# Full 128-wide blocks for the row transposes and the dt products of a fused patch-embedding, scan and expert layer

**Trace summary.** The page is one execution under the profiler, slowest core; times in us unless marked ns, Lnnn a source line. Parts: engine busy times, 40 slices in busy tenths (PEclk is TensorE's granted clock), DMA queues, the critical chain, the costliest instruction groups (busy, mean ns, idle before and its releaser), DMA issues.

```text
span 553.1 us, 12044 instructions; the slowest of 8 cores (551.7 to 553.9 us)
## 1 busy us (share of the span) xinstructions
PE 496.1 (90%) x4272; PEld 359.0 (65%) x4272; DVE 461.9 (83%) x1142; ACT 348.6 (63%) x801; POOL 269.6 (49%) x262
## 2 busy tenths in 40 slices
PE   1866587789979999999999999999999999997996
PEld 1844444656657776777678667876687667775664
DVE  2849967879698999898989899989988998976763
ACT  2147657567745877677676876687666767844431
POOL 8556456214652665346733764275415533572422
PEclk9959758979989999999999999999999999999999
DMA  8675120000000300040004000300010000000100
GB/s 226 225 183 128 36 85 1 23 1 2 1 1 13 118 1 1 4 128 2 1 1 130 2 2 1 94 37 2 2 44 2 2 1 29 16 3 0 52 2 25
DMA packets 7483, 22.51 MB, mean 41 GB/s; under 512 B 960, under 2 KB 1280, under 8 KB 7424
## 3 DMA queue, kind: packets, MB, share of 16 engines
q1 hardware_dynamic: 7424, 21.75, 13.3%
HBM read 16.88 MB, written 2.41 MB: 35 GB/s over the span
## 4 chain that ended last, share of the span: by engine, by line
PE 43%; DVE 32%; issue 12%; POOL 6%; ACT 5%; DVEq 1%; POOLq 0%; ACTq 0%
DVE conv L1056 5%; PE mix L1372 3%; DVE ft L1265 3%; DVE fh L1275 3%; DVE acc L1289 3%; PE down L1637 3%; DVE wgt L1117 2%; DVE sp L1018 2%; PE down L1639 2%; PE down L1638 2%; PE gate L1617 2%; POOL pat_lo L532 2%; PE mix L1378 2%; PE mix L1405 2%; PE gate L1621 2%
## 5 line engine op out<-in xcount | busy, mean ns | idle before, releaser
L604 POOL TENSOR_TENSOR fh_lo<-fh,fh_hi 128x384 f16<-128x384 f32 (+1 forms) x96 | 94.6, 987 | 88.7 <-ACT fh_hi L813 88.5
L806 ACT ACTIVATE ft<-gate 128x384 f32<-128x384 f32 (+1 forms) x96 | 47.3, 494 | 48.6 <-PE gate L1621 48.2
L1637 PE MATMUL down<-down_hi,fh_hi 128*128 128x192 f16 (+1 forms) x300 | 74.1, 247 | 3.4 <-DVE acc L1289 1.9
L1639 PE MATMUL down<-down_hi,fh_lo 128*128 128x192 f16 (+1 forms) x300 | 73.8, 246 | 0.0
L1638 PE MATMUL down<-down_lo,fh_hi 128*128 128x192 f16 (+1 forms) x300 | 73.7, 246 | 0.0
L1056 DVE SCALAR_TENSOR_TENSOR conv<-xpad,cols,conv 128x392 f32<-128x392 f32 x96 | 67.7, 706 | 2.3
L1265 DVE SCALAR_TENSOR_TENSOR ft<-ft,gate 128x384 f32<-128x384 f32 (+1 forms) x96 | 53.3, 555 | 17.8 <-ACT ft L806 17.5
L813 ACT ACTIVATE fh_hi<-fh 128x384 f16<-128x384 f32 (+1 forms) x96 | 50.6, 527 | 18.7 <-DVE fh L1275 16.4
L1275 DVE TENSOR_TENSOR fh<-ft,up 128x384 f32<-128x384 f32 (+1 forms) x96 | 53.3, 555 | 1.7
L782 ACT ACTIVATE decay<-mix,ncum 98x196 f32<-98x196 f32 x96 | 40.4, 421 | 10.3 <-PE mix L1500 7.8
L1117 DVE SCALAR_TENSOR_TENSOR wgt<-decay,gm 98x588 f32<-98x588 f32 x48 | 39.4, 832 | 1.0 <-ACT decay L783 0.9
(11 more groups left out here) (293 smaller groups left out, 1633.8 us busy)
## 6 DMA issues: line engine op xcount, KB each, us to landing
patches<-in_patches SPq DMA_DIRECT2D x16, 576.0 KB, 6.9
out<-acc SPq DMA_DIRECT2D x8, 288.0 KB, 2.1
acc<-h SPq DMA_DIRECT2D x7, 288.0 KB, 2.4
ft<-in_experts_gate SPq DMA_DIRECT2D x2, 384.0 KB, 3.3
fh<-in_experts_up SPq DMA_DIRECT2D x2, 384.0 KB, 3.9
conv<-in_tok_w SPq DMA_DIRECT2D x1, 576.0 KB, 4.0
y<-in_out_weights SPq DMA_DIRECT2D x1, 576.0 KB, 12.9
zb<-in_w SPq DMA_DIRECT2D x1, 547.0 KB, 9.9
```

The costliest lines, as they stand in the source:

```text
L604: gp.tensor_tensor(fh_lo[:, e % 2, k, c], fh[:, (t - 1) % 2, c], fh_hi[:, e % 2, k, c], ALU.subtract).then_inc(flo_ready.sem, 1)
L806: A(ft[:, t % 2, c], gate_ps[t % 2][:, c], ACT.Tanh, scale=0.5).then_inc(ft_ready.sem, 1)
L1637: M(out, hi, down_hi[:, w], start=(k == 0), stop=False, skip_group_check=True)
L1639: ins = M(out, lo, down_hi[:, w], start=False, stop=(k == NF - 1), skip_group_check=True)
```

**Timings so far.**

| quantity | before |
|---|---|
| time, median of 2 runs | 556.31 us (556.1 to 556.53) |
| profiled execution: its time / span of its slowest core | 556.05 us / 553.9 us |
| TensorE matmul busy | 496.1 us (90%), 4272 instructions |
| TensorE weight load busy | 359.0 us (65%), 4272 instructions |
| VectorE busy | 461.9 us (83%) |
| ScalarE busy | 348.6 us (63%) |
| GpSimd busy | 269.6 us (49%) |
| GpSimd fill of a 128 x 8 float32 tensor, in the prologue | 0.1 us |
| chain of waits, by engine | TensorE 43%, VectorE 32%, issue 12%, GpSimd 6%, ScalarE 5% |

**Computes.**

```python
h  = patches @ W.T + b + pos                       # 768 -> 192
x  = layernorm(layernorm(h)) * ln_w + ln_b         # transposed in "ta", "tb"
z, xBC, dt = split(x @ in_proj_w, (384, 512, 6))   # dt: 6 heads
xBC = silu(causal_conv4(xBC));  dt = softplus(dt + dt_bias)
y  = selective_scan(x_heads, dt, -exp(A_log), B, C) + D * x_heads
y  = rmsnorm(y * silu(z)) * rms_w @ out_proj_w
h  = h + layernorm(h) + (y * sigmoid(x @ gate_w + gate_b)) @ out_w + out_b
f  = layernorm(h)                                  # transposed in "t2a", "t2b"
h  = h + shared_expert(f) + sum over the best 2 of 3 routed experts
```

**Patch.** The buffers of normed rows get 64 more columns and the transposed inputs 30 more (T_WIDE = 422), filled with zeros by GpSimd at the start. Every row transpose takes weights 128 columns wide; in tb and t2b the columns behind the 64 wanted ones belong to the next tile or to the zero columns, and land in rows of PSUM that nobody reads. The block of left-over tokens in ta and tb is transposed with all 128 rows instead of 64. The dt products take 128 tokens from the start of each half image instead of 98 and write 128 rows of PSUM, of which 98 are read.

```diff
 TILES = T // H
+T_WIDE = T - H + 128
 KA, KB = 128, 64
...
-CONSTS = 21
+CONSTS = 24
...
         base = sb("base", [128, TILES, MODEL])
-        rows1 = sb("rows", [128, TILES, MODEL])
-        rows2 = sb("rows2", [128, TILES, MODEL])
+        rows1_all, rows2_all = sb("rows", [128, TILES * MODEL + KB]), sb("rows2", [128, TILES * MODEL + KB])
+        rows1, rows2 = (x[:, 0:TILES * MODEL].rearrange("p (j n) -> p j n", j=TILES) for x in (rows1_all, rows2_all))
         stats, small = sb("stats", [128, TILES, 6]), sb("small", [128, 6, TILES])
         roots2_in, roots2 = sb("roots2_in", [128, TILES]), sb("roots2", [128, TILES])
-        xa_hi, xa_lo, xb_hl = sb("xa_hi", [KA, T], F16), sb("xa_lo", [KA, T], F16), sb("xb_hl", [128, T], F16)
+        xa_hi, xa_lo, xb_hl = sb("xa_hi", [KA, T_WIDE], F16), sb("xa_lo", [KA, T_WIDE], F16), sb("xb_hl", [128, T_WIDE], F16)
         dt_raw = sb("dt_raw", [H, TILES, HEADS])
...
                 gp.memset(tensor[:, FULL, :], 0.0).then_inc(rests_zero, 1)
+            for tail in (rows1_all[:, TILES * MODEL:], rows2_all[:, FULL * MODEL:]):
+                gp.memset(tail, 0.0).then_inc(rests_zero, 1)
             pool.wait_ge(s_const, len(fills))
...
             gp.memset(fb_up[0:KB, :], 0.0).then_inc(s_const, 1)
+            pool.wait_ge(s_const, CONSTS - 3)
+            for tail in (xa_hi[:, T:T_WIDE], xa_lo[:, T:T_WIDE], xb_hl[:, T:T_WIDE]):
+                gp.memset(tail, 0.0).then_inc(s_const, 1)
             pool.wait_ge(s_const, CONSTS)
...
                     act.wait_ge(full.sem("gb", g - 1), full.at("gb", g - 1))
-                hi_a(g, "ta", xa_hi[:, :], hi_ready)
+                hi_a(g, "ta", xa_hi[:, 0:T], hi_ready)
-                hi_a(g, "tb", xb_hl[0:KB, :], hi_ready)
+                hi_a(g, "tb", xb_hl[0:KB, 0:T], hi_ready)
...
                 if g == 0 and s:
-                    dve.wait_ge(rests_zero, 2)
+                    dve.wait_ge(rests_zero, 4)
                     dve.wait_ge(rest_full, 1)
...
                 dve.wait_ge(hi_ready.sem, hi_ready.at(g, 1))
-                V.tensor_tensor(xa_lo[:, :], mix("ta", g)[0:KA, 0:T], xa_hi[:, :],
+                V.tensor_tensor(xa_lo[:, 0:T], mix("ta", g)[0:KA, 0:T], xa_hi[:, 0:T],
                                 ALU.subtract).then_inc(emptied.sem("ta", g), 1)
                 dve.wait_ge(hi_ready.sem, hi_ready.at(g, 2))
-                V.tensor_tensor(xb_hl[KB:128, :], mix("tb", g)[0:KB, 0:T], xb_hl[0:KB, :],
+                V.tensor_tensor(xb_hl[KB:128, 0:T], mix("tb", g)[0:KB, 0:T], xb_hl[0:KB, 0:T],
                                 ALU.subtract).then_inc(emptied.sem("tb", g), 1)
...
                 if g == GROUPS - 1:
-                    dve.wait_ge(rests_zero, 2)
+                    dve.wait_ge(rests_zero, 4)
                 n = late_tiles(g)
...
                     pe.wait_ge(s_const, CONSTS)
+                    pe.wait_ge(rests_zero, 4)
                 for u in units:
                         pe.wait_ge(emptied.sem(u, g), emptied.at(u, g) - 1)
+                flat = rows1_all if src is rows1 else rows2_all
                 for u, c, width in zip(units, (0, KA), (KA, KB)):
                         t = MAIN - g * REST
-                        nc.tensor.transpose(mix(u, g)[0:width, t:t + RESTS], src[0:RESTS, FULL, c:c + width], ident[0:RESTS, 0:RESTS])
+                        nc.tensor.transpose(mix(u, g)[:, t:t + 128], flat[:, FULL * MODEL + c:FULL * MODEL + c + 128], ident[:, :])
                     for j in range(FULL if src is rows1 else late_tiles(g)):
                         m = ROWS[j]
-                        ins = nc.tensor.transpose(mix(u, g)[0:width, j * 128:j * 128 + m], src[0:m, j, c:c + width],
+                        ins = nc.tensor.transpose(mix(u, g)[:, j * 128:j * 128 + m], flat[0:m, j * MODEL + c:j * MODEL + c + 128],
                                                   ident[0:m, 0:m])
...
                 for j in range(TILES):
-                    t = slice(j * H, (j + 1) * H)
-                    ins = five_rows(mix(u, g)[0:H, j * HEADS:(j + 1) * HEADS],
+                    t = slice(j * H, j * H + 128)
+                    ins = five_rows(mix(u, g)[:, j * HEADS:(j + 1) * HEADS],
                                     (w1a_hi[:, c], w1a_lo[:, c], w1b_hi[:, c], w1b_lo[:, c]), xa_hi[:, t], xa_lo[:, t], xb_hl[:, t], True)
...
                 five(mix(u, g)[0:width, 0:T], w1a_hi[:, cols], w1a_lo[:, cols], w1b_hi[:, cols], w1b_lo[:, cols],
-                            xa_hi[:, :], xa_lo[:, :], xb_hl[:, :]).then_inc(full.sem(u, g), 1)
+                            xa_hi[:, 0:T], xa_lo[:, 0:T], xb_hl[:, 0:T]).then_inc(full.sem(u, g), 1)
```

**Outcome.** The kernel needs nearly the same time, 0.42% more.

| | before | after |
|---|---|---|
| median of the runs | 556.07 us | 558.17 us |
| ratio, 95% interval | 1 | 1.0042 (1.003 to 1.0053) |
| profiled execution: time / spans of the cores | 556.05 / 551.7 to 553.9 us | 557.75 / 552.6 to 555.2 us |
| steady group (fourth to seventh), 8 cores | 57.47 to 57.51 us, one 58.21 | 58.14 to 58.34 us |

The account below looks back on a forecast made before the run. TensorE was taken to set the pace in the steady part. 556.3 - 3.2 (dt) + 0.5 (transposes) + 0.3 (fills) = 553.9, put at 554.2 us for gain lost in waits, range 551.8 to 556.4.

Parts of the forecast that it names:

- TensorE sets the pace, so its saving comes off nearly whole.: Steady part, 120 to 500 us: TensorE busy 370.39 of 380 us, so savings there count nearly whole unless VectorE limits next.
- dt: 25 instead of 45 ns a product, 0.40 us a group.: dt step, 20 products a group: 128 weight columns instead of 98 save 20 ns each, 3.2 us over 8 groups.
- The transposes: 0.03 us more for a set, the block of left-over tokens neutral.: Row transposes: widening 64 columns to 128 costs 0.5 us over 16 sets; the left-over block's added columns and saving cancel.
- Fills: 0.3 us ahead of the first embedding.: Prologue: five small GpSimd fills of at most 64 columns put 0.3 us on the way to the first embedding.
- The strongest way to the other side: TensorE's gain vanishes into waits for VectorE and left-over blocks cost more: 557.5 us; slower by over 2% had chance 0.02.
- dearer blocks of left-over tokens: Full-width transposes with 128 moving columns for the left-over block cost 0.1 us more for each of 16.
- The time within 2%: Whole kernel: measured time stays within 2% of the time before, chance 0.96.

**Why the prediction was wrong.**

The forecast was 554.2 us (551.8 to 556.4), a little faster; measured were 558.17 us, ratio 1.0042 (1.003 to 1.0053). The main cause of the measured outcome: in every steady group two operations of GpSimd now start ahead of two operations of VectorE and hold them up, so that the group (two images, 392 tokens) takes 58.30 instead of 57.51 us. GpSimd's are fh_lo and y_lo, the low float16 parts of the experts' hidden values and of the scan output; VectorE's are wgt, a head weight of the scan, and conv, a tap of the convolution. With all of the change kept and GpSimd made to come second at these two places, the kernel took 553.98 us, 4.2 us less than the change.

- **"TensorE sets the pace, so its saving comes off nearly whole."** This is the step that failed. It was read from a busy time of 370.39 in 380 us. But matmuls overlap, and the busy time does not show which wait is on the path. In the steady group GpSimd works without a pause from 15.04 to 23.04 us (two low parts of the patches, an fh_lo, a step of the scan output, an fh_lo), and VectorE's next wgt begins at 23.08, before the change and after it: the softplus step ahead of it came up 0.49 us earlier, met the last fh_lo and took 0.69 instead of 0.21 us. From there to the gate product of the experts, 31 us into the group, VectorE leads, and TensorE stands waiting at the end of it. All that the change saves lies ahead of that point and turned into waiting. The kernel with the order put right shows what the saving is worth: 0.82 us less TensorE work made the group 0.1 us shorter (57.41 against 57.51), and TensorE's waits at the gate products grew from 3.1 to 5.6 us in all.
- **The saved time moved other engines.** The forecast held that a vanished saving leaves the time about where it was. TensorE's earlier products brought ScalarE's outputs earlier by up to 0.8 us, and GpSimd, which waits for them, got ahead of VectorE. Before, y_lo came up 0.12 us behind the start of the third tap and fh_lo began 0.70 us behind that of wgt; 0.39 to 0.43 us of saving flipped the first (with the wide dt products alone the group took 57.81 us, with the wide transposes alone 57.80), 0.82 us flipped both. Giving TensorE 0.76 us of useless products per group put both back, and the kernel took 554.62 us. The Trainium skill, SBUF — State Buffer, section Who interferes with whom, says that a VectorE instruction with two SBUF inputs contends with a GpSimd instruction that reads SBUF. By that rule it is wgt, conv and the low parts that meet, and the trace agrees: with y_lo ahead of one of them the three taps take 2.54 instead of 1.95 us, and with fh_lo ahead two wgt take 2.16 instead of 1.44 us.
- **dt: 25 instead of 45 ns a product, 0.40 us a group.** The size was right: 0.39 us a group. The Trainium skill, TensorE: Matmul & The Clock Gate, section Weight-path perf modes — Fast Weight Load (FWL) and DoubleRow, has this faster load for 128 weights that are not float32; by that rule dt gains from 98 to 128 columns, and the trace agrees (a load of 99 instead of 142 ns, five starts in 0.12 instead of 0.23 us).
- **The transposes: 0.03 us more for a set, the block of left-over tokens neutral.** Wrong in sign. The set of eight at ta and tb went from 1.30 to 0.96 us and started 0.09 us sooner behind the product ahead of it, a gain of 0.43 us a group. Widening 64 weight columns to 128 cost nothing: the six transposes of t2a and t2b, where only the width changed, took 0.68 us in both. The gain came from the 64-row block of left-over tokens, which is now a full one like its neighbours. It more than doubled the shift that reordered the engines.
- **Fills: 0.3 us ahead of the first embedding.** The forecast took all five for 64 columns at most; one has 256, as it also covers the fourth row tile. The fills show 0.13 to 0.31 us each, and yet the first embedding product starts at 11.84 us after against 12.26 before (means of eight cores); nothing of them reached the path that can be seen.
- **The strongest way to the other side** named the saving vanishing into waits for VectorE, which happened, and dearer blocks of left-over tokens, which did not (they got cheaper). Its 1.6 us for these on top of 556.3 us would make 557.9, not the 557.5 us that it named. That either is near the measured 558.17 us is luck, as the hold-up of VectorE was in no part of the forecast. The time within 2% held.

**What to carry to other kernels.**

Where several engines take turns in a fixed rotation, follow one group from end to end and find which engine holds each stretch before pricing a saving; a busy share of 97% over the whole does not say it. Then look at what the earlier results will release: if a GpSimd operation that reads SBUF and a VectorE operation with two SBUF inputs come up within some tenths of a microsecond of each other (0.12 and 0.70 us here), a saving elsewhere can flip their order, and the one on the path pays. A changed mean duration of instructions that were not touched is the mark of it: the mean of the conv taps went from 706 to 743 ns, while their median stayed at 627. A wait that makes GpSimd come up while VectorE is in the operation to be protected cured it here (57.41 us a group); a wait until that operation was over handed the collision to the next one (57.97 us).

**What was not expected of the hardware.**

- VectorE operations that came up while GpSimd ran fh_lo or y_lo waited until it was through, and short ones suffered most in proportion: a softplus step with one SBUF input and 24 columns (TENSOR_SCALAR) took 0.66 us beside y_lo and 0.17 us without. Not all of them did: ft, which multiplies one SBUF input by one in PSUM, took 0.54 us beside fh_lo and without it. Whoever begins first wins: y_lo takes 0.93 us when first and 1.31 us when it comes up behind the start of a tap.
- Four transposes, from the second of ta to the second of tb, took 0.43 us with 128 rows throughout and 0.65 us when one of the four had 64 rows, though that one moved only half as many columns. Over the whole set, from the product ahead of it to the next one, the two 64-row blocks cost 0.43 us.
- One execution of the kernel before held groups of 57.5 us and, on core 0, one of 58.21 us, in which y_lo came up on the other side of the start of a tap. The flip explains a part of the 0.7 us, as this group's taps already began 0.18 us late.
